# Router products of two mixture-of-experts stages computed in the norm stages ahead of them, and one Exp for all tokens

**Trace summary.** How to read it: one execution, slowest core, us unless ns; L and a number is a source line. 1 busy time by engine, 2 the same in 40 slices (tenths; PEclk the granted TensorE clock), 3 DMA queues, 4 the chain that set the end, 5 groups by cost and what they waited for, 6 DMA issues and landing times. The chain is left out here.

```text
span 2712.9 us, 36079 instructions
## 1 busy us (share of the span) xinstructions
PE 2460.0 (91%) x13916; PEld 963.3 (36%) x13916; DVE 1710.1 (63%) x2878; ACT 1285.8 (47%) x1505; POOL 904.1 (33%) x745
## 2 busy tenths in 40 slices
PE   7489999999999689998867899999999998769998
PEld 3233333333333243332645433333333332243232
DVE  6655454454545256556656689998888883048887
ACT  1323333333333355554335676666666666643332
POOL 5247787777778600000248830000000000100000
PEclk9689999999999879999878999999999999969999
DMA  2000000000000113332000000000000000035554
GB/s 69 18 1 1 1 1 1 1 1 1 1 1 1 27 63 125 125 110 89 1 10 2 1 2 1 1 1 1 1 1 1 1 1 1 1 90 170 171 171 143
DMA packets 34858, 95.65 MB, mean 35 GB/s; under 512 B 8736, under 2 KB 12773, under 8 KB 34381
## 3 DMA queue, kind: packets, MB, share of 16 engines
q1 hardware_dynamic: 34688, 93.36, 10.8%
HBM read 90.42 MB, written 2.72 MB: 34 GB/s over the span
## 5 line engine op out<-in xcount | busy, mean ns | idle before, releaser
L1207 DVE TENSOR_REDUCE at_mx<-at_max_ps 128x1 f32<-128x512 f32 (+3 forms) x1152 | 670.0, 640 | 138.4 <-PE at_max_ps L1059 87.2
L1136 ACT ACTIVATE at_probs<-at_exp_ps 128x1024 f32<-128x1024 f32 (+3 forms) x576 | 523.7, 951 | 263.5 <-PE at_exp_ps L1081 203.8
L664 POOL TENSOR_TENSOR at_total<-at_total,at_probs 128x1024 f32<-128x1024 f32 x224 | 528.5, 2359 | 124.1 <-ACT at_probs L616 106.6
L711 DVE CUSTOM_DVE_ANT_0 at_with_bias<-at_max_ps,at_spread 128x1024 bf16<-128x1024 f32 x256 | 313.3, 1224 | 332.6 <-PE at_max_ps L533 332.6
L616 ACT ACTIVATE at_probs<-at_exp_ps 128x1024 f32<-128x1024 f32 x256 | 262.1, 1024 | 395.9 <-PE at_exp_ps L562 388.9
L1059 PE MATMUL at_max_ps<-at_KT,at_QT 96*128 96x512 bf16 (+3 forms) x1152 | 370.0, 370 | 4.2 <-DVE at_mx L1207 3.5
L1081 PE MATMUL at_exp_ps<-at_QT,at_KT 99*128 99x512 bf16 (+3 forms) x1152 | 330.8, 364 | 6.9 <-ACT at_probs L1136 5.0
L1502 PE MATMUL moe_up<-XT,moe_w 64*128 64x512 f32 x1280 | 333.7, 636 | 1.1 <-DVE moe_hidden L1626 0.8
L1444 DVE TENSOR_TENSOR moe_hidden<-moe_hidden,moe_gate_wide 128x1024 f32<-128x1024 f32 (+1 forms) x152 | 253.0, 1670 | 85.8 <-DMA moe_gate_wide<-moe_gates_scratch 84.5
L1096 PE MATMUL at_o_ps<-at_probs,at_V 128*32 128x512 f32 (+3 forms) x2304 | 288.2, 572 | 12.1 <-ACT at_probs L1136 12.0
L1179 POOL TENSOR_TENSOR at_heads<-at_heads,at_rec 128x1024 f32<-128x1024 f32 x16 | 30.4, 1902 | 742.2 <-DVE at_rec L1225 742.0
(11 more groups left out here) (280 smaller groups left out, 2616.0 us busy)
## 6 DMA issues: line engine op xcount, KB each, us to landing
moe_gate_wide<-moe_gates_scratch SPq DMA_DIRECT2D x128, 512.0 KB, 4.1
moe_gate_wide<-moe_gates_scratch SPq DMA_DIRECT2D x48, 192.0 KB, 3.2
inv_rows<-x_rows_dram SPq DMA_DIRECT2D x8, 264.0 KB, 7.4
inv_chan<-x_chan_dram SPq DMA_DIRECT2D x4, 512.0 KB, 6.2
moe_gate_wide<-moe_gates_scratch SPq DMA_DIRECT2D x16, 128.0 KB, 2.7
out_dram<-U SPq DMA_DIRECT2D x16, 128.0 KB, 3.1
moe_w<-moe_w_dram SPq DMA_DIRECT2D x3, 576.0 KB
moe_w<-moe_w_dram SPq DMA_DIRECT2D x2, 704.0 KB
```

Of the source, the lines that this page charges most:

```text
L664: pool.tensor_tensor(block_sum, block_sum, probs[:, n % PROBS, :, :], ALU.add).then_inc(total_step, 1)
L711: dve.tensor_tensor_reduce(with_bias[:, :], max_ps[:, :, :].rearrange("p a q -> p (a q)"), spread[:, start:start + 1024], 1.0, LOWEST, ALU ...
L1136: act.activation(probs[:, units % PROBS, :, c0:QB], exp_ps[slot % 2][:, :, c0:QB], ACT.Exp, scale=HD ** -0.5).then_inc(slot_done, 1)
L1207: dve.tensor_reduce(mx[:, n % 2, h * SUB + s, c:c + 1], max_ps[maxes % MAX_BUFS][:, 0:keys], AX.X, ALU.max).then_inc(max_read, 1)
```

**Old kernel.**

- median of 3 runs: 2720.88 us (2714.79 to 2722.85)
- the profiled execution: 2714.74 us
- span in its profile: 2712.9 us
- PE busy: 2460.0 us, 91%
- DVE busy: 1710.1 us, 63%
- ACT busy: 1285.8 us, 47%
- POOL busy: 904.1 us, 33%
- granted PE clock, 942 to 961 us (first norm): 0.50
- granted PE clock, 2383 to 2403 us (second norm): 0.50
- granted PE clock, 1000 to 1010 us (first expert stage): 1.00

**Reference program.**

```python
# first expert stage; x is the layer norm of h
shared = gelu(x @ W1s + b1s) @ W2s + b2s
rw = softmax(x @ Wr, axis=-1)                    # 64 channels -> 8 experts
topw, topi = top_k(rw, 2)
topw = topw / sum(topw)
mask = sum(one_hot(topi, 8) * topw[..., None])
h1 = gelu(einsum('bsd,edf->bsef', x, W1p) + b1p)
routed = einsum('bsed,bse->bsd', einsum('bsef,efd->bsed', h1, W2p) + b2p, mask)
...
# second expert stage; flat is the RMS norm of x
probs = softmax(flat @ router_w.T, axis=-1)
tp, ti = top_k(probs, 2)
tp = tp / (sum(tp) + 1e-9)
for e in range(8):
    hh = silu(flat @ w1[e].T) * (flat @ w3[e].T)
    out = out + weights[:, e:e + 1] * (hh @ w2[e].T)
```

**Modification.** The norm stages ahead of both expert stages also make the router products. PE makes those of group g-1 after ACT has copied that group to XT and before it transposes group g; the products of the last group come at the end. They fill two PSUM banks, one for each image, and ACT copies both to `logits` in SBUF as the norm stage's last act. The three batches in the expert stage are gone. There DVE subtracts the largest logit for all 64 tiles at once, and ACT runs one Exp over all of them; the rest of the gating stays block by block.

```diff
+def norm_stage(nc, name, H, XT, ident, centred, eps, gain=None, U=None, paired=False, load=None, experts=None):
...
+        logits_ps = [ctx.enter_context(nc.psum_tensor(f"{name}logits_ps{a}", [P, QB], F32)) for a in range(B if experts else 0)]
...
+                if experts is not None:
+                    act.wait_ge(logits_mm, NG)
+                    for a in range(B):
+                        act.activation(experts.logits[:, :, :].rearrange("p (t b) e -> p b t e", b=B)[:, a],
+                                       logits_ps[a][:, 0:NT * NE].rearrange("p (t e) -> p t e", e=NE),
+                                       ACT.Copy).then_inc(logits_in, 1)
+                    act.wait_ge(logits_in, B)
...
             def _(pe):
+
+                def route(g):
+                    pe.wait_ge(xt_ready, g + 1)
+                    for j in range(g * G // B, (g + 1) * G // B):
+                        for a in range(B):
+                            mm = pe.matmul(logits_ps[a][:, j * NE:(j + 1) * NE], XT[half(a), j * P:(j + 1) * P],
+                                           experts.router_weights[half(a), :], start=True, stop=True)
+                    mm.then_inc(logits_mm, 1)
+
+                if experts is not None:
+                    pe.wait_ge(experts.router_in, 16 * len(experts.router))
                 for g in range(NG if turns else 0):
+                    if g and experts is not None:
+                        route(g - 1)
...
                     mm.then_inc(transposed, 1)
+                if experts is not None:
+                    route(NG - 1)
...
-    steps = [("logits", 0, 0)]
+    steps = [("route", 0, 0)]
...
-        if b < LATE_LOGITS:
-            steps.append(("logits", b + 1, 0))
...
                 if nb == 0:
-                    eng.wait_ge(router_in, 16 * 3)
-                    eng.wait_ge(logits_in, B)
-                    centre(rows, first_centred)
-                elif nb == 1:
-                    eng.wait_ge(logits_in, 2 * B)
-                    centre(slice(B * SUB, T), rest_centred)
-                    yield
-                eng.wait_ge(exp_ready, min(nb, 1) + 1)
+                    over_experts(col[:, 0, :], logits[:, :, :], ALU.max)
+                    eng.tensor_tensor(g["p"][:, :, :], logits[:, :, :], wide(col[:, 0, :]), ALU.subtract).then_inc(centred, 1)
+                    eng.wait_ge(exp_ready, 1)
...
-                    if step == "logits":
-                        if n == 0:
-                            pe.wait_ge(router_in, 16 * 3)
-                        for j in range(late[n - 1], late[n]) if n else range(SUB):
-                            for a in range(B):
-                                bank = later_ps[a] if n else first_ps[a]
-                                mm = pe.matmul(bank[:, j * NE:(j + 1) * NE], XT[half(a), j * P:(j + 1) * P],
-                                               wr[half(a), :], start=True, stop=True)
-                        mm.then_inc(logits_mm, 1)
-                        if n == 0:
-                            pe.wait_ge(w_in, 16 * weights.loads)
+                    if step == "route":
+                        pe.wait_ge(w_in, 16 * weights.loads)
...
-                def exponentials(rows, centred):
-                    act.wait_ge(centred, 1)
-                    act.activation(g["p"][:, rows, :], g["p"][:, rows, :], ACT.Exp).then_inc(exp_ready, 1)
-
                 for step, n, i in steps:
                     k = n % PER
-                    if step == "logits" and n in (0, LATE_LOGITS):
-                        src, t0, t1 = (later_ps, SUB, NT) if n else (first_ps, 0, SUB)
-                        act.wait_ge(logits_mm, n + 1)
-                        for b in range(B):
-                            act.activation(logits[:, B * t0:B * t1, :].rearrange("p (t b) e -> p b t e", b=B)[:, b],
-                                           src[b][:, t0 * NE:t1 * NE].rearrange("p (t e) -> p t e", e=NE),
-                                           ACT.Copy).then_inc(logits_in, 1)
-                        if n == 0:
-                            exponentials(slice(0, B * SUB), first_centred)
-                            act.wait_ge(w_in, 16 * weights.loads)
-                    elif step == "gate" and n == shared + 1:
-                        exponentials(slice(B * SUB, T), rest_centred)
+                    if step == "route":
+                        act.wait_ge(centred, 1)
+                        act.activation(g["p"][:, :, :], g["p"][:, :, :], ACT.Exp).then_inc(exp_ready, 1)
+                        act.wait_ge(w_in, 16 * weights.loads)
...
-                    if step == "logits" and n == 0:
+                    if step == "route":
                         for _ in first_gates:
                             pass
-                    elif step == "logits" and n == LATE_LOGITS:
-                        next(gates)
...
-            norm_stage(nc, "ln2_", H, XT, ident, True, 1e-5, paired=True, load=weights.load)
+            norm_stage(nc, "ln2_", H, XT, ident, True, 1e-5, paired=True, load=weights.load, experts=weights)
```

More of the change, by code:

```diff
@@ L248, in _ @@
                         dve.tensor_tensor(v_sum[a][:, k, :], part[a], v_tmp[:, a, :], ALU.add).then_inc(v_sum_ready[a], 1)
-def norm_stage(nc, name, H, XT, ident, centred, eps, gain=None, U=None, paired=False, load=None):
+def norm_stage(nc, name, H, XT, ident, centred, eps, gain=None, U=None, paired=False, load=None, experts=None):
     turns = U is None
@@ L269, in norm_stage @@
         var_ready, xc_ready = sem("var_ready"), sem("xc_ready")
+        logits_mm, logits_in = sem("logits_mm"), sem("logits_in")
+        half = lambda a: slice(a * C, (a + 1) * C)
+        logits_ps = [ctx.enter_context(nc.psum_tensor(f"{name}logits_ps{a}", [P, QB], F32)) for a in range(B if experts else 0)]
         def rows(x, g):
@@ L1225, in _ @@
                         dve.reciprocal(rec[:, :, :], heads[:, :, :, C]).then_inc(rec_ready, 1)
-LATE_LOGITS = 2
 def moe_steps(per_block, shared, early):
@@ L1295, in __init__ @@
         b2 = None if gated else sb("b2", [2 * C, C])
-        self.tensors = wr, w1, w2, rank, b1, b2
+        self.tensors = w1, w2, rank, b1, b2
+        self.router_weights, self.logits = wr, sb("logits", [P, T, NE])
         self.router_in, self.w_in = sem("router_in"), sem("w_in")
@@ L1334, in moe_stage @@
         sem = stage_semaphores(nc, ctx, name)
-        wr, w1, w2, rank, b1, b2 = weights.tensors
+        w1, w2, rank, b1, b2 = weights.tensors
+        logits = weights.logits
         gate = sb("gate", [P, 2, SUB * B, C])
@@ L1338, in moe_stage @@
         gate_wide = sb("gate_wide", [P, GB, B, QB])
-        logits = sb("logits", [P, T, NE])
         g = {n: sb("g_" + n, [P, T, NE]) for n in ("p", "eq", "oh", "p2")}
@@ L1345, in moe_stage @@
         up = [ps(f"up{i}", [P, B, QB]) for i in range(2)]
-        logits_ps = ps("logits_ps", [P, B, QB])
         o_ps = ps("o_ps", [P, QB])
         fin_ps = ps("fin_ps", [P, QB])
-        router_in, w_in = weights.router_in, weights.w_in
-        logits_mm, logits_in = sem("logits_mm"), sem("logits_in")
+        w_in = weights.w_in
         gate_step, gate_step_rest = sem("gate_step"), sem("gate_step_rest")
-        first_centred, rest_centred = sem("first_centred"), sem("rest_centred")
+        centred = sem("centred")
         exp_ready, cols_zero = sem("exp_ready"), sem("cols_zero")
@@ L1362, in moe_stage @@
         by_tile = lambda x: x.rearrange("p (b t) c -> p t b c", b=B)
-        first_ps, later_ps = (logits_ps[:, 0, :], logits_ps[:, 1, :]), (o_ps, fin_ps)
-        late = [SUB + i * (NT - SUB) // LATE_LOGITS for i in range(LATE_LOGITS + 1)]
         def gating(eng, stepped, blocks):
@@ L1381, in wide @@
                 return a.unsqueeze(2).broadcast_to([P, a.shape[1], NE])
[L1383 to L1387, removed]
             for nb in blocks:
@@ L1476, in _ @@
                     sp.wait_ge(out_written, 16 * B * NB)
-                sp.wait_ge(weights.router_in, 16 * 3)
             @block.tensor
@@ L1509, in _ @@
                             pe.wait_ge(cols_zero, 1 + shared)
-                            pe.wait_ge(logits_in, 2 * B)
                         if fins:
@@ L1981, in final_stages @@
             weights = ExpertWeights(nc, c2, "moe1_", t, F1, 0, True)
-            norm_stage(nc, "rms2_", U, XT, ident, False, 1e-6, gain=gains[:, 1:2], paired=True, load=weights.load)
+            norm_stage(nc, "rms2_", U, XT, ident, False, 1e-6, gain=gains[:, 1:2], paired=True,
+                       load=weights.load, experts=weights)
             moe_stage(nc, "moe1_", t, U, XT, ident, weights, F1, 0, True, 1e-9, residual=H, out=out)
```

**Effect.** New time over old: 1.0028, so close to no change.

The changed kernel takes 2724.07 us (median of 20 runs, 2718.6 to 2732.64), the kernel before 2716.43 us in 20 runs beside it (2709.19 to 2724.34). The ratio is 1.0028, 95% interval [1.0017, 1.0039]: slower by 4.6 to 10.6 us. The profiled span is 2719.9 us.

A forecast was written before the change was run, and what follows sets the result against it. PE, busy 91% of the span, sets the pace. Norms plus 10 and 12 us against expert stages minus 11 and 9 give about plus 2, the second Exp minus 1: 2722 us, range 2711 to 2731.

The forecast's parts named there:

- the norms' growth of 22 us: Both norms: router products lengthen the first by 10 us and the second by 12 us.
- the expert stages' 20 us: Both expert stages: without the three batches, gates reach gate_t earlier, minus 11 and minus 9 us.
- the 1 us for the second Exp: ACT in the expert stages: the second Exp and its two table loads vanish, counted as minus 1 us.
- Little overlaps in the norm; a group's products cost 3.4 us: Norms: products wait for the copy to XT, next transposes wait behind them; 16 products cost 3.4 us a group.
- The clock stays at 1.2 GHz in the norms: PE in both norms: granted clock stays at 0.50, as in a stretch of nothing but router products.
- A record costs 107 ns at that clock: Router products on PE: 56 records, two for each product, take 6.0 us at granted clock 0.50.
- The expert stages give back 11 and 9 us: Expert stages' starts: gates 13 and 12.5 us after the last copy, from 24 and 21.5; minus 11 and 9 us.
- the first gating on DVE holds up the second up step: Second expert stage: the first gating on DVE still delays the second up step, so this stage recovers less.
- its way to 2731 us: Expert stages' starts: clock stays at 0.50 for want of dense work, each recovers only 6 us; slower 0.19.

**Why the prediction was right, and where its sizes were off.**

The prediction was a change within 0.3%, 2722 us, with slower slightly ahead of faster in its chances. Measured were 2724.07 us, plus 0.28% (0.17% to 0.39%).

The mechanism held: the norms lose about what the expert stages gain. That the time lies only 2 us from the forecast is in part luck. The forecast added 1 us to a kernel before of 2720.88 us, the median of three runs; beside the changed kernel that one took 2716.43 us, so the change cost 7.6 us, most of the 0.3% that was allowed. In its sum the norms' growth of 22 us became 24.9, the expert stages' 20 us became 19.4, and the 1 us for the second Exp was not seen: plus 1 became plus 5.5 in the profiles' stretches.

The main cause of the outcome: the router products moved from the expert stages, where PE had been busy without a gap, into a chain of copy, products and transposes in the norms, where they cost length as well. The norms grew by 11.3 and 13.6 us; the expert stages' starts, up to the copy of their first gates, gave back 11.7 and 7.7 us. That leaves plus 5.5 us, which lies within the measured 4.6 to 10.6. Two runs show that the products in the norms, and their place there, carry it. With the products made behind the next transposes, same work at the same clock, the norms were 2.7 and 4.0 us shorter and the ratio to the kernel before was 1.0002 [0.9989, 1.0015]. With the products left out of the norms (and nowhere else made) it was 0.996 [0.9945, 0.9974].

Step by step:

- *Little overlaps in the norm; a group's products cost 3.4 us.* Right: 3.5 us from the first product to the next transposes, and a group takes 6.6 to 6.7 us where some 6.35 was reckoned. The forecast growth of 10 and 12 us became 11.3 and 13.6 us, through the handovers between engines and a slightly later start of the expert stage (0.88 us behind the norm's last copy, 0.70 before). In the sum this is the most mis-sized term, 2.9 us too low.
- *The clock stays at 1.2 GHz in the norms.* Right: a granted clock of 0.50 in both, before and after, in every run here, though PE's busy time there rose from 7.9 to 22.0 us.
- *A record costs 107 ns at that clock* (a float32 product stands in the trace as two records). Right for a run of them: in the kernel before 50 records start from 967.10 us on and take 5.34 us. The 56 in 6.00 us that the forecast took for router products alone include two of the up products behind them, which changes nothing in the price. A batch of 32 with its ends takes 3.59 us, 112 ns each. The Trainium skill, "TensorE: Matmul & The Clock Gate", section "LDWEIGHTS (loading the stationary operand)", says that a weight load takes its number of columns divided by 1.2, in ns; for the 128 columns of each record that makes an estimate of 107 ns. The trace agrees at 1.2 GHz; at 2.4 GHz the records of the kernel before came every 55 ns (18 in 1.00 us from 976.08 us on), so there the estimate does not hold and the price follows the clock.
- *The expert stages give back 11 and 9 us.* The first gave 11.7, the second 7.7; the two errors nearly cancel. That the first gating on DVE holds up the second up step was in the sum; that PE would run the second start at a mean clock of 0.51, while the first had 0.86, was not. The prediction had named such a low clock, at both starts and with 6 us given back by each, as its way to 2731 us: it came at one of the two. The first start owes some of its gain to its clock: with the products behind the transposes or left out the code of that stage is the same, but the clock was 0.65 and 0.64 and the start 1.6 and 1.8 us longer. With DVE's first product ahead of most of the gating the second start fell from 13.1 to 10.6 us, but the timed kernel was not faster (1.0038 [1.0026, 1.0051]); why is not shown.
- *The vanished second Exp is worth 1 us.* Not seen: with Exp in two parts again the ratio was 1.0022 [1.0011, 1.0034] where the changed kernel's is 1.0028, and the norms and expert stages together differed by 0.6 us. The table loads that vanish are there in the trace of before, 1.28 us each (in the second stage at 2430.35 and 2432.24 us), on an engine that PE seldom waited for. The Trainium skill, "ScalarE: Activation LUTs", section "What ACT_TABLE_LOAD costs", gives about 1283 ns for a load; the trace agrees.

Open: what the products would cost in a norm at 2.4 GHz was not tried. Why the second start stayed at 0.50 until just before its end is only in part the gap that DVE makes, since with DVE's first product ahead of most of the gating its first 7 us still ran at 0.50.

**What to carry to other kernels.**

Idle time on an engine is no free room if the work put there depends on what that engine's next work waits for: read the chain of copy, product and next transposes, and count the moved work in full unless something runs beside it. If such work has to go there, put it behind the next piece that doesn't depend on it; that alone made the two norms 6.7 us shorter here and took the ratio to the kernel before from 1.0028 to 1.0002. And price both ends at the clock of their own stretch, since the stage that loses the work and the stage that gets it may run at different ones.

**What the runs showed of the hardware.**

In the kernel before, PE's clock fell twice right behind a stretch that was full of router products. Its windows there, router products in the first and third, up products in the second and fourth (stretch, length, busy time with records, granted clock, DMA share, GB/s):

```profile
...
976.00:979.00 3.00, 3.00 (x58) 1.00 0.00 0
979.00:982.00 3.00, 3.00 (x10) 0.51 0.00 0
2409.00:2412.00 3.00, 3.00 (x53) 0.96 0.00 0
2412.90:2415.00 2.10, 2.10 (x10) 0.50 0.00 0
...
```

The stretch ahead of each fall is full of records, nearly all of them router products, and the up products behind it ran at 1.2 GHz. With the products gone from the expert stage its first stretch, up to the copy of the first gates, had 0.86 in the three profiles whose norm is that of the changed kernel, but 0.65 and 0.64 in those with the products behind the transposes and left out, against 0.62 before. The expert stage's code is the same in the changed kernel and in these two; the clock rose some 3 us after its start at 973.56 us in the changed kernel (0.50 up to 976.0 us, 1.00 from 977.5 us on) and some 9 us after it in the two. So the products are not all that decides there. The clock also fell without them: with the products left out, PE's clock stood at 1.00 in 2414.5 to 2416.0 us, a stretch of the second expert stage in which PE waited for DVE and made no matmul, and at 0.50 in 2417.5 to 2419.0 us.

The same code takes different times: from the start of the third layer norm to the start of the second expert stage's norm nothing was changed in any run, and the profiles gave 1102.49 us (Exp in two parts), 1106.24 us (before) and 1112.59 us (products left out), the first with the least busy time of PE, the last with the most. The window of PE over that stretch with Exp in two parts:

```profile
...
1285.49:2387.98 1102.49, 1001.33 (x6350) 0.95 0.01 2
...
```

The same stretch with the products left out:

```profile
...
1274.89:2387.48 1112.59, 1012.63 (x6350) 0.94 0.01 2
...
```

This scatter of 10 us between single profiles is larger than the effect, which is why stretches were compared and not spans, and why the outcome is read from the medians of many runs.
